# A Mamba layer with a fused FFN: step size, convolution and tail steps rescheduled, half of the first x projection in the scan's banks

## The diff under test

Ahead of the loop, the first four blocks of the x projection of chunk 0 are summed in the four banks psX, channel by channel, as each u is ready; the other four follow as before in psG, with two crep groups after each. Their weights get places of their own: blocks 0 to 3 in `weff`, loaded in four quarters by channel, blocks 4 to 7 in `wxr` and `hl`. In the loop, the step size (matmul, softplus, GpSimd's part) is placed two states sooner; GpSimd's convolution is placed tap by tap; the tail's steps and the gate are placed one to three states later, and the output projection in states 3, 5, 7, 9 for 3, 4, 6, 7.

```diff
+        dt_time = {}
+        for n in range(1, NC * NT):
+            c_, j_ = n // NT, n % NT
+            dt_time[G(c_ - 1, 15, 2) if j_ == 0 else G(c_, 0, 0) if j_ == 1 else G(c_, j_ - 2, 14)] = n
...
+        def pool_wxq(e, q):
+            e.dma_start(out=weff[:, :].rearrange("p (d x) -> p d x", d=4)[:, :, q * 512:(q + 1) * 512],
+                        in_=dw_x[:, 0:4, q * 512:(q + 1) * 512]).then_inc(ld_wxq[q].sem, ld_wxq[q].up("x"))
...
-            for k in range(3):
...
+        def pool_conv(e, c, j, k):
...
-            if it < 15 and s == 6:
-                pool_dtw(e, n + 1)
+            if g - 6 in dt_time and it < 15:
+                pool_dtw(e, dt_time[g - 6])
...
+            for tap in range(3):
+                t = g - (4 + 2 * tap if c > 0 else (5, 6, 8)[tap])
+                if t in xz_time and xz_time[t][1] % 2 == 0:
+                    pool_conv(e, xz_time[t][0], xz_time[t][1] // 2, tap)
...
-            e.wait_ge(ld_x0[2].sem, ld_x0[2].of(2))
+            e.wait_ge(ld_x0[1].sem, ld_x0[1].of(1))
...
+        def pe_xpre(e, j):
+            e.wait_ge(ac_silu.sem, ac_silu.of(0, j))
+            e.wait_ge(ld_wxq[j // 4].sem, ld_wxq[j // 4].of("x"))
+            for d in range(4):
+                mm = e.matmul(psX[d][:, 0:CH], wx_of(0, d)[0][:, j * 128:(j + 1) * 128], uslot(0, j),
+                              start=(j == 0), stop=(j == 15))
+                if j == 15:
+                    mm.then_inc(pe_g.sem, pe_g.up("xp", 0, d))
...
-            if it < 15 and s == 0:
-                pe_dt(e, n + 1)
+            if g in dt_time:
+                pe_dt(e, dt_time[g])
...
-            if c > 0 and it in (1, 4, 7, 10) and s in (3, 4, 6, 7):
-                pe_out(e, c - 1, (it - 1) // 3, (s - 3) // 3, (s - 3) % 3)
-            if c > 0 and it in (2, 5, 8, 11) and s == 14:
+            if c > 0 and it in (1, 4, 7, 10) and s in (3, 5, 7, 9):
+                pe_out(e, c - 1, (it - 1) // 3, (s - 3) // 4, (s - 3) % 4 // 2)
+            if c > 0 and it in (2, 5, 8, 11) and s == 15:
                 pe_ffn(e, c - 1, (it - 2) // 3, 0)
...
             for j in range(16):
                 pe_xz(e, 0, 2 * j)
+                if j >= 9:
+                    pe_xpre(e, j - 9)
+            for j in range(7, 16):
+                pe_xpre(e, j)
             for q in range(4):
                 pe_bc(e, 0, q)
-            for d in range(8):
+            for d in range(4, 8):
                 pe_xp(e, 0, d, 0)
                 pe_xp(e, 0, d, 1)
-                pe_crep(e, 0, d)
-                if d == 2:
+                pe_crep(e, 0, 2 * d - 8)
+                pe_crep(e, 0, 2 * d - 7)
+                if d == 6:
                     pe_mask(e)
...
-            if it < 15 and s == 3:
-                ac_softplus(e, n + 1)
+            if g - 3 in dt_time:
+                ac_softplus(e, dt_time[g - 3])
...
-            if c > 0 and it in (1, 4, 7, 10) and s in (7, 10):
-                ac_out(e, c - 1, (it - 1) // 3, (s - 7) // 3)
+            if c > 0 and it in (1, 4, 7, 10) and s in (7, 11):
+                ac_out(e, c - 1, (it - 1) // 3, (s - 7) // 4)
...
+            for d in range(4):
+                ac_xp(e, 0, d)
             ac_bc(e, 0)
...
-            if s == GW and n > 0:
+            if s == GW + 1 and n > 0:
                 v_gate(e, n - 1)
...
-            if c > 0 and it in (1, 4, 7, 10) and s == 12:
+            if c > 0 and it in (1, 4, 7, 10) and s == 13:
                 v_tail1(e, c - 1, (it - 1) // 3)
```

More of the change, by code:

```diff
@@ L154, in build_nc @@
         ld_wdt = [sig(f"ld_wdt{i}", 16) for i in range(2)]
-        ld_wx = [sig(f"ld_wx{i}", 16) for i in range(NWX + 4)]
+        ld_wx = [sig(f"ld_wx{i}", 16) for i in range(NWX)]
+        ld_wxq = [sig(f"ld_wxq{i}", 16) for i in range(4)]
+        ld_wx0 = [sig(f"ld_wx0{i}", 16) for i in range(4)]
         ld_wbc = sig("ld_wbc", 16)
@@ L269, in wx_of @@
         def wx_of(c, d):
-            if c == 0 and 2 <= d < 6:
-                return weff[:, (d - 2) * 2048:(d - 1) * 2048], d
+            if c == 0:
+                return (weff[:, d * 2048:(d + 1) * 2048] if d < 4 else
+                        (wxr[:, 0:2048], wxr[:, 2048:4096], hl[:, 0:2048], hl[:, 2048:4096])[d - 4]), None
             return wxr[:, (d % NWX) * 2048:(d % NWX + 1) * 2048], d % NWX
         def wx_before(c, d):
-            if c == 0:
-                return (0, d - 6) if d >= 6 else None
+            if c == 1 and d < NWX:
+                return (0, 4 + d)
             return (c, d - NWX) if d >= NWX else (c - 1, 8 - NWX + d)
@@ L438, in pool_wx, with pool_wx0 @@
             dst, p = wx_of(c, d)
-            if wx_before(c, d):
-                e.wait_ge(pe_g.sem, pe_g.of("xp", *wx_before(c, d)))
+            e.wait_ge(pe_g.sem, pe_g.of("xp", *wx_before(c, d)))
             e.dma_start(out=dst, in_=dw_x[:, d, :]).then_inc(ld_wx[p].sem, ld_wx[p].up(c, d))
+        def pool_wxq(e, q):
+            e.dma_start(out=weff[:, :].rearrange("p (d x) -> p d x", d=4)[:, :, q * 512:(q + 1) * 512],
+                        in_=dw_x[:, 0:4, q * 512:(q + 1) * 512]).then_inc(ld_wxq[q].sem, ld_wxq[q].up("x"))
+        def pool_wx0(e, d):
+            e.dma_start(out=wx_of(0, d)[0], in_=dw_x[:, d, :]).then_inc(ld_wx0[d - 4].sem, ld_wx0[d - 4].up("x"))
         def pool_diag(e, c, s):
@@ L489, in pool_carry @@
                 po_cy.sem, po_cy.up("lo", n))
-        def pool_conv(e, c, j):
+        def pool_conv(e, c, j, k):
             n = c * NT + j
@@ L495, in pool_conv @@
             t = ctap[:, 0:CH]
-            e.wait_ge(ac_g.sem, ac_g.of("xz", c, "x", j))
-            for k in range(3):
[L498 to L501, removed]
-                e.wait_ge(po_cv.sem, po_cv.n)
-                e.tensor_tensor(a, a, t, ALU.add).then_inc(
-                    po_cv.sem, po_cv.up("conv", c, j) if k == 2 else po_cv.up("sum", c, j, k))
+            if k == 0:
+                e.wait_ge(ac_g.sem, ac_g.of("xz", c, "x", j))
+            if po_cv.n:
+                e.wait_ge(po_cv.sem, po_cv.n)
+            e.tensor_scalar(t, raw[:, k:k + CH], wcol[:, j * 4 + k:j * 4 + k + 1], 1.0, ALU.mult,
+                            ALU.mult).then_inc(po_cv.sem, po_cv.up("tap", c, j, k))
+            e.wait_ge(po_cv.sem, po_cv.n)
+            e.tensor_tensor(a, a, t, ALU.add).then_inc(
+                po_cv.sem, po_cv.up("conv", c, j) if k == 2 else po_cv.up("sum", c, j, k))
         def pool_norm(e, key, dst, src, o):
@@ L577, in pool_weff @@
             if d == 0:
-                e.wait_ge(pe_g.sem, pe_g.of("xp", 0, 5))
+                e.wait_ge(pe_g.sem, pe_g.of("xp", 0, 3))
             e.indirect_dma_start(weff[:, d * 1024:(d + 1) * 1024], None, dffn_w,
@@ L600, in pool_between @@
                 pool_lnorm(e, *ln_time[g - 2])
-            if c > 0 and it in (1, 4, 7, 10) and s == 14:
+            if c > 0 and it in (1, 4, 7, 10) and s == 15:
                 pool_norm1(e, c - 1, (it - 1) // 3)
                 pool_x2(e, c - 1, (it - 1) // 3)
-            if c > 0 and it in (2, 5, 8, 11) and s == 7:
+            if c > 0 and it in (2, 5, 8, 11) and s == 8:
                 pool_norm2(e, c - 1, (it - 2) // 3)
@@ L636, in pool_between @@
             if c > 0:
-                if it in (3, 6, 9, 12) and s == 10:
+                if it in (3, 6, 9, 12) and s == 11:
                     pool_norm3(e, c - 1, (it - 3) // 3)
@@ L646, in pool_program @@
                             in_=dw_in[:, 2 * i:2 * i + 2, :]).then_inc(ld_win0[i].sem, ld_win0[i].up(0))
+            for q in range(4):
+                pool_wxq(e, q)
             e.dma_start(out=wbc[:], in_=dw_bc).then_inc(ld_wbc.sem, ld_wbc.up("bc"))
-            for d in range(6):
-                pool_wx(e, 0, d)
+            for d in range(4, 8):
+                pool_wx0(e, d)
             pool_wdt(e, 0)
@@ L656, in pool_program @@
             for s in range(NS):
-                if s in (4, 8):
-                    pool_wx(e, 0, 5 + s // 4)
                 pool_diag(e, 0, s)
@@ L706, in pe_xp @@
             if half == 0:
-                e.wait_ge(ld_wx[p].sem, ld_wx[p].of(c, d))
+                if c == 0:
+                    e.wait_ge(ld_wx0[d - 4].sem, ld_wx0[d - 4].of("x"))
+                else:
+                    e.wait_ge(ld_wx[p].sem, ld_wx[p].of(c, d))
                 e.wait_ge(ac_silu.sem, ac_silu.of(c, 15))
@@ L892, in pe_between @@
                 pe_crep(e, c, s + 10)
-            if c > 0 and it in (2, 5, 8, 11) and s in (10, 11):
-                pe_l2t(e, c - 1, (it - 2) // 3, s - 10)
-            if it < 15 and s == 0:
-                pe_dt(e, n + 1)
-            if it == 15 and s == 2 and c < LASTC:
-                pe_dt(e, n + 1)
+            if c > 0 and it in (2, 5, 8, 11) and s in (12, 13):
+                pe_l2t(e, c - 1, (it - 2) // 3, s - 12)
+            if g in dt_time:
+                pe_dt(e, dt_time[g])
             if g in z_time:
@@ L1029, in ac_xp @@
             b = (c % 2) * 8 * CH
```

(40 more changed lines are left out.)

## The computation

```python
xz = LN(x) @ W_in                    # 1024 -> 2 x 2048
u, z = split(xz)
u = silu(conv1d(u, 4 taps, causal))
dt_in, B, C = split(u @ W_x)         # 2048 -> 1024 + 16 + 16
dt = softplus(dt_in @ W_dt)          # 1024 -> 2048
h[t] = exp(dt[t] * A) * h[t-1] + dt[t] * B[t] * u[t]     # 16 states per channel
y = (sum over states of h * C + u) * silu(z)
x2 = x + LN(y @ W_out)
out = x2 + LN(LN(x2) @ W[idx] + b[idx])                  # idx = argmax(logits + gumbel)
```

## Where the time went without the edit

| what | before |
|---|---|
| median of 3 runs | 1838.0 us (1836.74 to 1842.13) |
| profiled execution | 1839.2 us |
| its span, slowest core | 1837.7 us (cores 1826.7 to 1837.7) |
| VectorE (DVE) busy | 1662.8 us, 90% |
| TensorE (PE) busy | 1378.1 us, 75% |
| ScalarE (ACT) busy | 1351.4 us, 74% |
| GpSimd (POOL) busy | 1031.2 us, 56% |
| mean granted TensorE clock, core 0 | 0.880 |
| VectorE busy in 160 to 560 us | 382.0 of 400 us |
| VectorE busy in 560 to 960 us | 362.4 of 400 us |
| VectorE busy in 960 to 1370 us | 372.9 of 410 us |
| VectorE busy in 1370 to 1780 us | 404.9 of 410 us |

### Its profile

How to read it: one execution, slowest core, us unless ns; L and a number is a source line. 1 busy time by engine, 2 the same in 40 slices (tenths; PEclk the granted TensorE clock), 3 DMA queues, 4 the chain that set the end, 5 groups by cost and what they waited for, 6 DMA issues and landing times.

```text
span 1837.7 us, 37825 instructions; the slowest of 8 cores (1826.7 to 1837.7 us)
## 1 busy us (share of the span) xinstructions
PE 1378.1 (75%) x10409; PEld 793.3 (43%) x10593; DVE 1662.8 (90%) x1623; ACT 1351.4 (74%) x2437; POOL 1031.2 (56%) x1075
## 2 busy tenths in 40 slices
PE   6677687777877868786878677777896676767677
PEld 2343444334444444444445344444454444444443
DVE  6557999999998989889999889898999999999997
ACT  6488789998687877878677878787867666666653
POOL 2313488885576777776466767787626433444300
PEclk9899698998988888898989898889898887888789
DMA  9546455674433333352523333334242111211201
GB/s 164 97 68 122 77 89 87 106 124 97 89 70 62 64 69 73 64 100 47 114 59 65 65 81 64 64 76 78 48 90 56 30 33 30 51 42 19 70 4 46
DMA packets 93084, 131.00 MB, mean 71 GB/s; under 512 B 33108, under 2 KB 55892, under 8 KB 92884
## 3 DMA queue, kind: packets, MB, share of 16 engines
q0 software_dynamic: 34992, 73.84, 26.4%
q1 hardware_dynamic: 57892, 54.73, 10.3%
HBM read 179.30 MB, written 23.07 MB: 110 GB/s over the span
## 4 chain that ended last, share of the span: by engine, by line
PE 31%; DVE 23%; issue 19%; ACT 14%; POOL 9%; DMA 1%; DVEq 1%; ACTq 0%; POOLq 0%; SPq 0%
DVE hl L1366 15%; PE psY L831 7%; ACT da L1101 6%; PE psX L810 6%; PE psG L712 5%; PE psG L739 4%; PE psG L699 4%; DVE hm L1378 3%; DVE st L1269 3%; PE psG L793 2%; POOL cacc L503 2%; POOL lnb L500 2%; ACT L1101 2%; PE psG L751 1%; ACT ub L1013 1%
## 5 line engine op out<-in xcount | busy, mean ns | idle before, releaser
L1366 DVE TENSOR_TENSOR_SCAN hl<-da,psX 128x512 bf16<-128x512 f32 x1024 | 1169.2, 1198 | 71.2 <-ACT da L1101 35.3
L1101 ACT ACTIVATE da<-dtt,pa 128x512 f32<-128x512 f32 x1024 | 723.1, 723 | 278.6 <-DVE hl L1366 274.4
L810 PE MATMUL psX<-diagB,wT 128*128 128x128 bf16 x4096 | 418.2, 235 | 341.3 <-DVE hl L1366 313.3
L810 PEld LDWEIGHTS psX<-diagB,wT 128*128 128x128 bf16 x4096 | 302.2, 104 | 506.4 <-issue 424.1
L1378 DVE TENSOR_TENSOR hm<-hl,crep 128x2048 bf16<-128x2048 bf16 x256 | 339.3, 1326 | 0.2 <-DVE hl L1366 0.2
L831 PE MATMUL psY<-hm,ident_sb 128*128 128x512 bf16 x940 | 297.4, 442 | 10.0 <-issue 4.6
L699 PE MATMUL psG<-hT,win 128*128 128x512 bf16 x860 | 237.2, 424 | 11.6 <-ACT zst L1023 4.6
L462 POOL TENSOR_TENSOR dtt<-dtt,sp 128x512 f32<-128x512 f32 x64 | 82.4, 1287 | 246.1 <-ACT sp L1085 241.4
L503 POOL TENSOR_TENSOR cacc<-cacc,lnb 128x512 f32<-128x512 f32 x144 | 202.0, 1403 | 21.7 <-POOL lnb L500 0.4
L500 POOL TENSOR_SCALAR lnb<-craw,wcol 128x512 f32<-128x512 f32 x144 | 136.3, 947 | 47.9 <-ACT tails L1006 31.0
L817 PE MATMUL psX<-cb,ident_sb 128*128 128x1 bf16 x1536 | 154.1, 170 | 11.8 <-POOL cb L488 11.8
(11 more groups left out here) (175 smaller groups left out, 1768.0 us busy)
## 6 DMA issues: line engine op xcount, KB each, us to landing
win<-w_in POOLq DMA_DIRECT2D x112, 256.0 KB, 5.2
wdt<-w_dt POOLq DMA_DIRECT2D x64, 256.0 KB, 5.2
wxr<-w_x POOLq DMA_DIRECT2D x28, 512.0 KB, 6.0
xr<-x SPq DMA_DIRECT2D x20, 512.0 KB, 6.2
d_sz<-zst SPq DMA_DIRECT2D x64, 128.0 KB, 2.7
szl<-d_sz SPq DMA_DIRECT2D x64, 128.0 KB, 4.4
y<-fb SPq DMA_DIRECT2D x13, 512.0 KB, 3.5
d_yg<-ygs SPq DMA_DIRECT2D x48, 128.0 KB, 2.0
```

The lines of the kernel that those rows point to most:

```text
L810: mm = e.matmul(psX[g % NX][:, q * 128:(q + 1) * 128], wT[:, p * CH + q * 128:p * CH + (q + 1) * 128], diagB[:, s * CH + q * 128:s * CH + ...
L1101: e.activation(da[:, b:b + CH], dtt[:, p * CH:(p + 1) * CH], AF.Exp, scale=pa[:, it * 16 + s:it * 16 + s + 1]).then_inc(ac_da.sem, ac_da.u ...
L1366: e.tensor_tensor_scan(hl[:, q * CH:(q + 1) * CH], da[:, b:b + CH], psX[g % NX][:, 0:CH], 0.0, ALU.mult, ALU.add).then_inc(v_ss.sem, v_ss. ...
```

## Forecast, written ahead of the run

The scan was taken to set the pace, with VectorE busy 1663 of 1838 us. Gains of 10.5 + 18 + 18 + 10 less 15 sum to 41.5 us, so 1796 us; range 1776 to 1822.

## Measured

Change in run time: -1.7%.

The changed kernel takes 1807.3 us (median of 4 runs, 1805.7 to 1812.1) against 1840.1 us for the kernel before on the same chip: ratio 0.9832, 95% interval 0.9818 to 0.9846, so 1.7% or 31 us faster. The prediction was 1796 us, with a range of 1776 to 1822.

The account below looks back on a forecast made before the run.

Parts of the forecast that it names:

- Ahead of the loop: Before the first scan: four x projection blocks run during the convolution, so the first scan starts about 10.5 us earlier.
- strongest way to be slower: Quartered weight loads come late and stall TensorE, crowded states delay 48 tiles by 0.5 us: 1850 us; slower: 0.07.
- Late decays: In the loop: split convolution taps and a sooner step size remove about 18 us of ScalarE's and VectorE's waits.
- The step size two states sooner: In the loop: counted with the split taps, together removing about 18 us of waits.
- The gate one scan later: In the loop: one more scan ahead of the gate hides about 18 of its 25.5 us wait for TensorE.
- The tail's statistics: In the loop's tail: one state later saves perhaps 10 us of a 28.4 us wait.
- Crowding of matmuls by the sooner step size: States 14 and 15: step-size matmuls stand next to the FFN's, which gives back about 15 us.

## Looking back

### Why the prediction was right in size and wrong in its parts

The time came out at 1807 us, 11 above the forecast and within its range: 31 us gained where 41.5 were summed. That the total fell into the range is in part luck: single steps missed in both directions, and the parts do not add up. The main cause is one that the prediction named but priced as one part of four: GpSimd's convolution, which ran in one piece of about 7 us and kept the step size behind it, and with it ScalarE and the decays, waiting. With the convolution by taps alone in the old kernel the time fell from 1839.0 to 1817.8 us (ratio 0.9875, 0.979 to 0.9961); with the convolution put back whole in the new kernel it rose to 1858.6 us, ratio 1.0108 (1.0013 to 1.0203) to the kernel before. So this part alone gives about 23 us (7 to 39), and undoing it costs 0.0276, about 51 us (33 to 68), more than the whole gain. Whether the shorter parts or their later places do it was not separated.

- **Ahead of the loop, 10.5 us were forecast; the first scan came 3 us sooner** (107.3 to 104.2 us, medians of the cores; in the four runs that kept this stretch and put parts of the loop back, 101.3 to 102.8). The step that failed is that the weights were expected in time; the prediction had named the late weights only as its strongest way to be slower. The weights of the new x projection came late: TensorE waited 8.43 us for them at 47.7 us, with the input projections behind it in its queue, and the convolution's last silu ended at 69.8 us instead of 63.8. The part behind it did pay: from the B and C projection to the first step-size matmul took 20.2 us instead of 33.4. On these cores, 13.2 us were saved there, but 9.3 us had been lost, since the B and C projection began at 73.3 us instead of 64.1. The DMA share was 1.04 in the stretch from 20 to 48 us, before and after, but it moved 150 GB/s where it had moved 167. The Trainium skill, in "Trainium Kernel Development and Optimization", section Key Constraints, says that DMAs issued from the SP, ACT and POOL queues all run on the same 16 DMA engines and interleave. The late loads here all stand in GpSimd's queue, so this trace shows the engines full (share 1.04) but not how queues compete: the eight loads ahead landed a median of 17.6 us after issue and the four quarters 39.0 us, behind them. That an order of the columns that leaves the quarters more time would give the 9 us back was not tried.
- **Late decays, 18 us forecast: the mechanism was right for 13.5 of the 35.3 us.** The prediction laid the whole wait to the step size that queues behind the convolution. But 21.8 us of it stood in chunk 0, where nothing waits for GpSimd's `cx`; only 13.5 us stood in the chunks with ScalarE's wait of 50.8 us. The taps by themselves cleared these 13.5 us and left 20.2 us in chunk 0. In the changed kernel the decays' wait did not fall (35.3 to 40.6 us): the sooner step size and the tail's new places put it back, at other states. In chunk 0 softplus now stands next to two silus and two table loads, and eight tiles that waited 1.3 us at state 8 now mostly wait 2.1 us at state 6. In chunks 1 and 2 the wait moved from tiles 1, 4, 7, 10 to 2, 5, 8, 11. There the residual's addition now stands ahead of the taps and takes 4.1 us, and GpSimd, late by it, runs the three taps in one piece again: from 583.7 to 591.2 us in one instance, and ScalarE waits 4.70 us at `cx`.
- **The step size two states sooner, counted into the same 18 us, gave nothing:** with it alone put back the kernel took 1806.7 us, the same. It costs 10 us in chunk 0 and gives 10.5 us in chunks 1 and 2.
- **The gate one scan later, 18 us forecast, measured 15** (10 to 20; gate put back alone: ratio 0.9913 against 0.9832). The size held, but not by itself: with only gate and tail moved the kernel took 1841.9 us, ratio 1.0017.
- **The tail's statistics, 10 us forecast: their wait went whole (28.4 us), but the gain is not shown.** With the tail put back alone the wait did not return, and the ratio was 0.9857 (0.981 to 0.9904) against 0.9832, which leaves room for a loss of 4 us as for a gain of 14. The new places cut the wait (to 8.0 us with gate and tail moved alone), and so did the taps (to 18.6 us alone): the statistics had waited for copies that stood behind ScalarE's wait for GpSimd, and behind silus and table loads besides. The new places also cost something: with the tail put back ScalarE's wait for `cx` was 13.5 us instead of 39.8. The prediction counted this wait and the decays' wait as two prices, and in part they had one cause.
- **Crowding of matmuls by the sooner step size, 15 us forecast as a loss, is there:** the scans' wait for the carry's matmuls rose from 5.4 to 24.2 us, and fell to 5.2 with the step size put back alone. The time did not fall with it, since the decays' wait rose to 47.6 us.

The terms do not add up because a freed wait is taken by the next one as long as GpSimd's queue holds the decays: with only gate and tail moved, 33 us of waits went and 43 us came at the decays.

The convolution is long on GpSimd: a tap took VectorE 0.8 us ahead of the loop (2.46 us for three, multiply and add in one instruction) and GpSimd 0.95 + 1.40 us on average, in two. The Trainium skill, in "GPSIMD Engine Reference", section 4.1, calls GpSimd about two times slower than VectorE for elementwise work of two inputs. The trace shows 1.75 times for the addition alone, 1.40 against 0.8 us, and nearly three times for a tap.

### What to carry to other kernels

Two waits in a list are two prices only if they have two causes: follow each back through the queues until it ends at work, and ask what stands behind the same instruction. On an engine that serves others in order, a long low-priority piece costs what waits behind it and not its own time; here placing it in parts had to come first, before the other moves gave anything. A wait must also be cut by stage before it is priced: here most of the decays' wait stood where the supposed cause could not act. And an instruction placed sooner in a queue for the sake of idle time takes along all that stands behind it: its data must be earlier than that, too.

### What the runs showed of the hardware that was not expected

- The same DMA share moved less: from 20 to 48 us a share of 1.04 stood for 167 GB/s before and 150 GB/s after, when part of the weights came in quarters, and packets under 2 KB were 57940 instead of 55892. The cause was not isolated.
- In the profiled execution of the changed kernel the granted TensorE clock differed by core. Cores 0 and 1 had 0.78 of 2.4 GHz from 1759 us on, a mix of the two levels (1.2 and 2.4 GHz), where the others had 0.93. From the last product to the end of VectorE's work they took 46.7 and 47.2 us, the other six 41.0. In the first 104 us cores 2 and 3 had 0.85 and 0.84 where the others had 0.93 or 0.94, and their first scans came at 109.9 and 113.0 us, the others' at 100.5 to 104.9. That execution took 1812.1 us, the median is 1807.3.
- GpSimd's time for the same instruction goes with what VectorE does meanwhile. In the kernel before, all 107 of the convolution's additions (128x512) that ran beside none of VectorE's products by C took 1.26 to 1.28 us. Of the 28 that overlapped with one for more than 0.6 us, the median was 2.05 us. For the multiplications it was 0.69 to 0.76 us (78 of them) and a median of 1.63 us (38).
